# Two GNN layers on one core: batches written out, variance on GpSimd, output formed by VectorE from PSUM

## The diff under test

- The loop is gone: all steps are written out, and semaphores count from zero.
- The statistics of the first norm run one batch further ahead (st1, nm1, rs1 in rings of 3), and the dots for the rows too.
- VectorE only takes the raw statistics (`bn_stats`) and, in the first norm, the mean; GpSimd does the sums, squares and powers of both variances and the split of the exponentials (`e_parts`). The second norm runs in halves of four blocks, from x1 on.
- The output is formed by VectorE: `max(y, 0) + px` straight from PSUM; ScalarE's positive copy and GpSimd's addition are gone. The residual bias `xb` is added in halves.
- The constant bias is set up on GpSimd; the order on TensorE, loads of constants and the small turning matmul change.

```diff
-            with eng.Fori(0, (B - 2) // SLOTS) as k:
-                for j in range(SLOTS):
-                    step(k, j)
...
+            def variance1(b):
+                s = b % X_RING
+                st = st1_sb[s]
+                df, sq, se, ss, v = (dv1_sb[:, i, :] for i in range(5))
+                pool.wait_ge(st1_ready, b + 1)
+                tt(df, st[:, :, 1], st[:, :, 4], ALU.subtract).then_inc(v1_step, 1)
+                tt(ss, st[:, :, 2], st[:, :, 5], ALU.add).then_inc(v1_step, 1)
+                pool.wait_ge(v1_step, 5 * b + 1)
+                tt(sq, df, df, ALU.mult).then_inc(v1_step, 1)
+                pool.wait_ge(v1_step, 5 * b + 3)
+                ts(se, sq, P / 4.0, P * EPS, ALU.mult, ALU.add).then_inc(v1_step, 1)
+                pool.wait_ge(v1_step, 5 * b + 4)
+                tt(v, se, ss, ALU.add).then_inc(v1_step, 1)
+                pool.wait_ge(v1_step, 5 * b + 5)
+                tt(rs1_sb[s][:], v, root_sb[:], ALU.pow).then_inc(rs1_ready, 1)
+
+            def variance2(b, h):
...
+                tt(df, st[:, :, 1], st[:, :, 4], ALU.subtract).then_inc(v2_step, 1)
+                tt(sm, st[:, :, 1:3], st[:, :, 4:6], ALU.add).then_inc(v2_step, 1)
...
+                tt(rs2_sb[s][:, t], v, root_sb[:, t], ALU.pow).then_inc(v2_step, 1)
+                pool.wait_ge(v2_step, n + 8)
+                tt(nb2_sb[s][:, t], nm, rs2_sb[s][:, t], ALU.mult).then_inc(nb2_ready, 1)
...
+            for t in range(B + 1):
+                if 2 <= t:
+                    at(variance1, t + 2)
+                    at(e_parts, t + 1)
+                at(lower_part, t - 1, 1)
+                at(variance2, t, 0)
...
+                else:
+                    at(add_bias, t + 1, 1)
+                    at(add_bias, t + 2, 0)
+                    at(variance2, t, 1)
+                    at(lower_part, t, 0)
...
-                nc.gpsimd.tensor_tensor(out_sb[t.slot][:, blocks, :], px_sb[:, blocks, :], pos_sb[:, blocks, :],
-                                        ALU.add).then_inc(out_ready, 1)
...
                 for u in range(T):
-                    ins = nc.vector.bn_stats(st[:, u, :], src[:, u, :])
-                ins.then_inc(step_sem, 1)
-                dve.wait_ge(step_sem, t.count(per, 1))
-                tt(sm, st[:, :, 1:3], st[:, :, 4:6], ALU.add).then_inc(step_sem, 1)
-                tt(df, st[:, :, 1], st[:, :, 4], ALU.subtract).then_inc(step_sem, 1)
-                dve.wait_ge(step_sem, t.count(per, 2))
-                ts(nm, sm[:, :, 0], -0.5, None, ALU.mult).then_inc(nm_ready, 1)
+                    ins = nc.vector.bn_stats(st[:, u, :], x_sb[b % X_RING][:, u, :])
+                ins.then_inc(st1_ready, 1)
+                dve.wait_ge(st1_ready, b + 1)
+                stt(nm1_sb[s][:], st[:, :, 1], -1.0, st[:, :, 4], ALU.mult, ALU.subtract).then_inc(nm1_ready, 1)
...
+            def finish(b, h):
...
+                stt(out_sb[s][:, half(h), :], y[:, half(h), :], 0.0, px_sb[:, half(h), :], ALU.max, ALU.add).then_inc(out_ready, 1)
...
+            for t in range(B + 2):
+                if 2 <= t:
+                    at(stats1, t + 2)
+                at(g_parts, t)
...
+                else:
+                    at(row_exponents, t + 1)
+                    at(dots, t + 1, 1)
+                    at(column_exponents, t + 1)
+                    at(add_attention, t, 0)
+                    at(column_weights, t + 1)
+                    at(stats2, t, 0)
+                    at(add_attention, t, 1)
+                    at(dots, t + 2, 0)
+                    at(stats2, t, 1)
+                at(finish, t - 2, 0)
+                at(finish, t - 2, 1)
...
-            def positive(t, half):
...
+            for t in range(B + 2):
+                at(row_sums, t)
...
+                at(spread_projection, t)
...
+                at(project, t - 2, 0)
+                at(project, t - 2, 1)
+                at(weighted, t)
+                at(product, t - 1, 0, range(0, HT))
+                at(product, t - 1, 1, range(0, HT))
+                if 2 <= t:
+                    at(column_sums, t + 1)
+                at(product, t - 1, 0, range(HT, T))
+                at(product, t - 1, 1, range(HT, T))
...
+                at(turn_sum, t + 1)
```

More of the change, by code:

```diff
@@ L30, with since @@
 P = 128
-SLOTS = 3
 CHUNKS = 4
 PARTS = 3
-H_SCALE = 4096.0
+ADJ_RING, X_RING, X1_RING, RING = 3, 3, 4, 2
+H_SCALE = 2.0 ** 15
 EPS = 1e-5
+ROOT = float(P) ** 0.5
 PROJ = 16 * 2
-CONSTS = 16 * 2
 LATE = 16 * 2
 WEIGHTS = 16 * 2
[L43 to L63, removed]
+def since(eng, signal, count):
+    if count > 0:
+        eng.wait_ge(signal, count)
 def build(nc, x, adj, w0, w0t, a, bias_a, bias_w, w1t, bias1, alpha, out):
@@ L70, in build, with at, half @@
     UC = T // CHUNKS
-    assert B == 8 and F == P and HT * F == 512
+    assert F == P and HT * F == 512
     x_d = x.rearrange("b (p t) f -> b p (t f)", t=T)
     out_d = out.rearrange("b (p t) f -> b p (t f)", t=T)
+    def at(op, b, *args):
+        if 0 <= b < B:
+            op(b, *args)
+    def half(h):
+        return slice(HT * h, HT * (h + 1))
     with ExitStack() as ctx:
@@ L78, in sb, with ring @@
             return ctx.enter_context(nc.sbuf_tensor(name, shape, dt))
-        def ring(name, shape, dt=F32):
-            return [sb(f"{name}{s}", shape, dt) for s in range(SLOTS)]
+        def ring(name, n, shape, dt=F32):
+            return [sb(f"{name}{s}", shape, dt) for s in range(n)]
         def psum(name, shape):
@@ L87, in sem @@
             return ctx.enter_context(nc.semaphore(name))
[L89 to L98, removed]
         def upper(words, dims, **sizes):
@@ L112, in build @@
[L112 to L116, removed]
+        x_sb = ring("x_sb", X_RING, [P, T, F])
+        xb_sb = ring("xb_sb", RING, [P, T, F])
+        r1_sb = ring("r1_sb", X_RING, [P, T, F])
+        x1_sb = ring("x1_sb", X1_RING, [P, T, F])
+        hi_sb = ring("hi_sb", RING, [P, T, F], F16)
+        lo_sb = ring("lo_sb", RING, [P, T, F], F16)
+        out_sb = ring("out_sb", RING, [P, T, F])
@@ new lines, in build @@
+        h2_sb = sb("h2_sb", [P, T, F])
+        neg_sb = sb("neg_sb", [P, T, F])
+        px_sb = sb("px_sb", [P, T, F])
+        gt_sb = sb("gt_sb", [P, T * P])
+        prod_sb = sb("prod_sb", [P, T, F])
+        st1_sb = ring("st1_sb", X_RING, [P, T, 6])
+        st2_sb = ring("st2_sb", RING, [P, T, 6])
+        nm1_sb = ring("nm1_sb", X_RING, [P, T])
+        rs1_sb = ring("rs1_sb", X_RING, [P, T])
+        rs2_sb = ring("rs2_sb", RING, [P, T])
+        nb2_sb = ring("nb2_sb", RING, [P, T])
@@ L139, in build @@
+        ej_sb = sb("ej_sb", [P, T])
         dots_sb = sb("dots_sb", [P, 2, T])
@@ L178, in build @@
         proj_in = sem("proj_in")
-        const_in = sem("const_in")
+        ba_in = sem("ba_in")
+        bw_in = sem("bw_in")
         late_in = sem("late_in")
         weights_in = sem("weights_in")
[L182 to L188, removed]
@@ L238, in build @@
-        gt_done = counted("gt_done", "pe")
-        y_done = counted("y_done", "pe")
-        def looped(eng, step):
-            with eng.Fori(0, (B - 2) // SLOTS) as k:
-                for j in range(SLOTS):
-                    step(k, j)
+        x_in = [sem(f"x_in{s}") for s in range(X_RING)]
+        adj_in = [[sem(f"adj_in{s}_{c}") for c in range(CHUNKS)] for s in range(ADJ_RING)]
+        out_stored = [sem(f"out_stored{s}") for s in range(RING)]
+        zero_ready, warmed, pick_step, pick_ready = sem("zero_ready"), sem("warmed"), sem("pick_step"), sem("pick_ready")
@@ L267, in step, with load_x @@
[L267 to L272, removed]
+            def load_x(b):
+                since(sp, r1_ready, 2 * (b - X_RING) + 2)
+                since(sp, xb_ready, 2 * (b - X_RING) + 2)
+                sp.dma_start(x_sb[b % X_RING][:].rearrange("p t f -> p (t f)"), x_d[b]).then_inc(x_in[b % X_RING], 16)
@@ L273, in _ @@
+            load_x(0)
+            load_adj(0)
+            sp.dma_start(bw_sb[:], bias_w.unsqueeze(0).broadcast_to((P, F))).then_inc(bw_in, 16)
             sp.dma_start(b1_sb[:], bias1.unsqueeze(0).broadcast_to((P, F))).then_inc(late_in, 16)
-            load_adj(Batch(0, 0), into_used=False)
-            load_x(Batch(0, 1), into_used=False)
-            load_adj(Batch(0, 1), into_used=False)
-            looped(sp, step)
+            for b in range(1, B):
+                load_x(b)
+                load_adj(b)
@@ new lines, in variance2 @@
+            def variance2(b, h):
+                s, n = b % RING, 8 * (2 * b + h)
+                st, t = st2_sb[s][:, half(h), :], half(h)
+                sm = sm2_sb[:, t, :]
+                df, sq, se, v, nm, ss = (dv2_sb[:, i, t] for i in range(6))
+                pool.wait_ge(st2_ready, 2 * b + h + 1)
+                tt(df, st[:, :, 1], st[:, :, 4], ALU.subtract).then_inc(v2_step, 1)
+                tt(sm, st[:, :, 1:3], st[:, :, 4:6], ALU.add).then_inc(v2_step, 1)
+                pool.wait_ge(v2_step, n + 1)
```

(284 more changed lines are left out.)

567 lines of the change are left out of this document (137 added, 430 removed).

## What the kernel has to compute

```python
h = jnp.maximum(_layernorm(x, axis=-1), 0.0)
x = x + _L0_gnn_ref(h, adj, ...)    # attention layer
h = jnp.maximum(_layernorm(x, axis=-1), 0.0)
x = x + _L1_gnn_ref(h, adj, ...)    # adj @ (h @ W.T), bias, PReLU

# layer 0
XW = X @ W; s_j = XW @ a_j; s_i = XW @ a_i
den = exp(s_i[:, :, None] + s_j[:, None, :] + bias_a)
num = A @ den
att = where(num != 0, den / num, 0)
H = A @ (att @ XW) + bias_W
# layer 1
g = adj_mat @ (clip @ W.T) + bias
where(g >= 0, g, prelu_a * g)
```

## Where the time went without the edit

| what | value |
|---|---|
| time, median of 3 | 184.89 us |
| span of the profiled execution | 181.2 us |
| VectorE (DVE) busy | 145.4 us (80%) |
| TensorE (PE) busy | 136.4 us (75%) |
| ScalarE (ACT) busy | 89.4 us (49%) |
| GpSimd (POOL) busy | 84.3 us (47%) |
| DMA, mean | 235 GB/s |
| chain that ended last, by engine | DVE 63%, issue 14%, PE 14%, ACT 4%, DMA 2% |

### One profiled run, no edit

One profiled execution on the slowest core, in us unless ns is written; L12 is line 12 of the kernel. 1 busy time (PEld: TensorE's weight loads), 2 busy tenths in 40 slices (PEclk: granted clock), 3 DMA queues, 4 the chain that ended last, 5 costly groups with the idle time before them and its releaser, 6 DMA issues.

```text
span 181.2 us, 4823 instructions
## 1 busy us (share of the span) xinstructions
PE 136.4 (75%) x1588; PEld 83.9 (46%) x1588; DVE 145.4 (80%) x673; ACT 89.4 (49%) x248; POOL 84.3 (47%) x75
## 2 busy tenths in 40 slices
PE   0111920799799998699889689969979995998980
PEld 0101710664377356534764247624763575354440
DVE  0788798869899999999873989998999986815433
ACT  3500151493493549445860758354944494047232
POOL 3080066068446942693168445684369316240500
PEclk9999999999975699879876996996975999699996
DMA  4799999981995269936993489648472000200023
GB/s 139 294 420 419 421 417 417 423 353 49 380 418 228 119 242 414 383 128 244 402 399 122 154 324 367 263 140 376 148 315 116 0 2 0 116 0 0 35 84 116
DMA packets 8005, 42.51 MB, mean 235 GB/s; under 512 B 1297, under 2 KB 1681, under 8 KB 3889
## 3 DMA queue, kind: packets, MB, share of 16 engines
q1 hardware_dynamic: 6048, 37.88, 52.5%
q10 hardware_dynamic: 1872, 4.27, 6.0%
q0 software_dynamic: 64, 0.13, 0.2%
HBM read 38.08 MB, written 4.19 MB: 233 GB/s over the span
## 4 chain that ended last, share of the span: by engine, by line
DVE 63%; issue 14%; PE 14%; ACT 4%; DMA 2%; DVEq 1%; ACTq 0%
DVE prod_sb L413 17%; DVE st_sb L396 13%; DVE x_sb L476 10%; PE GT L785 8%; DVE gv_sb L454 4%; DVE px_sb L497 3%; DVE gv_sb L458 3%; DMA x_sb<-x 2%; PE Y L798 2%; ACT h_sb L594 2%; PE HS L756 1%; DVE sm_sb L399 1%; PE R L739 1%; PE Q L739 1%; DVE df_sb L400 1%
## 5 line engine op out<-in xcount | busy, mean ns | idle before, releaser
L785 PE MATMUL GT<-adj_sb,hi_sb 128*128 128x512 bf16 x128 | 56.9, 445 | 0.2 <-DVE lo_sb L506 0.2
L785 PE MATMUL GT<-adj_sb,lo_sb 128*128 128x512 bf16 x128 | 56.3, 440 | 0.0
L316 POOL TENSOR_TENSOR out_sb<-px_sb,pos_sb 128x512 f32<-128x512 f32 x14 | 18.3, 1306 | 36.9 <-DVE px_sb L497 31.1
L396 DVE BATCH_NORM_STATS2 st_sb<-x_sb 128x6 f32<-128x128 f32 x128 | 26.3, 278 | 6.0 <-issue 3.6
L413 DVE SCALAR_TENSOR_TENSOR prod_sb<-r_sb,wa_sb 128x128 f32<-128x128 f32 x128 | 30.6, 303 | 0.2 <-issue 0.2
L594 ACT ACTIVATE h_sb<-x_sb,nb_sb,rs_sb 128x128 f32<-128x128 f32 x64 | 26.2, 480 | 1.6 <-POOL nb_sb L307 1.6
L577 ACT ACTIVATE r_sb<-x_sb,nm_sb 128x128 f32<-128x128 f32 x64 | 19.5, 387 | 10.5 <-DVE nm_sb L402 8.0
L798 PE MATMUL Y<-w1t_sb,gt_sb 128*128 128x128 f32 x128 | 19.7, 302 | 4.8 <-ACT gt_sb L608 4.8
L305 POOL TENSOR_TENSOR rs_sb<-v_sb,half_sb 128x8 f32<-128x8 f32 x8 | 13.2, 1648 | 21.6 <-DVE v_sb L490 21.6
L785 PEld LDWEIGHTS GT<-adj_sb,hi_sb 128*128 128x128 f16 x128 | 14.0, 109 | 19.8 <-issue 8.6
L785 PEld LDWEIGHTS GT<-adj_sb,lo_sb 128*128 128x128 f16 x128 | 13.8, 108 | 19.1 <-issue 8.1
(11 more groups left out here) (70 smaller groups left out, 161.8 us busy)
## 6 DMA issues: line engine op xcount, KB each, us to landing
adj_sb<-adj SPq DMA_DIRECT2D x32, 1024.0 KB, 7.0
x_sb<-x SPq DMA_DIRECT2D x8, 512.0 KB, 8.9
out<-out_sb ACTq DMA_DIRECT2D x7, 512.0 KB, 2.7
out<-out_sb ACTq DMA_DIRECT2D x2, 256.0 KB, 2.0
w0t_sb<-w0t ACTq DMA_DIRECT2D x1, 64.0 KB, 4.0
bw_sb<-bias_w SPq DMA_DIRECT2D x1, 64.0 KB, 5.3
w_sb<-w POOLq DMA_DIRECT2D x1, 64.0 KB, 5.6
b_sb<-bias SPq DMA_DIRECT2D x1, 64.0 KB, 6.0
```

The source lines that it names most:

```text
L316: nc.gpsimd.tensor_tensor(out_sb[t.slot][:, blocks, :], px_sb[:, blocks, :], pos_sb[:, blocks, :], ALU.add).then_inc(out_ready, 1)
L396: ins = nc.vector.bn_stats(st[:, u, :], src[:, u, :])
L785: ins = mm(GT[:, h, :], part[t.slot][:, c, :], adj_hi[t.slot][:, HT * h:HT * (h + 1), c, :], start=(c == 0 and part is hi_sb), stop=(c == ...
```

## Timing with the edit

Change in run time: +18.7%.

The changed kernel takes 219.28 us (217.33 to 220.81), against 184.57 us for the kernel before on the same chip: a ratio of 1.187, 95% interval 1.176 to 1.199. It is some 35 us slower. The profiled span is 217.8 us, against 181.2 us.

A forecast was written before the change was run, and what follows sets the result against it. The prediction took VectorE to bound the steady steps, with TensorE's 16.65 us soon the next bound. From 184.89 us it subtracted 10 us over seven steps and 2 us for the loop's turn: about 173 us, range 166 to 183 us.

The forecast's parts named there:

- a shorter step on VectorE: Steady steps: VectorE, busy 18.03 us of 18.90 us, partly held by large GpSimd operations, would save about 1.5 us net per step.
- The prediction's contrary case: Steady steps: chains of small dependent operations fill GpSimd, products come late, step 19.5 us, kernel about 189 us; chance of slower 0.13.
- 1.5 us less per step: Steady step: net of VectorE time removed (2.1, 1.0, 1.0 us) and added (1.6 us output, 1.0 us holds elsewhere).
- the small 128x8 scaling behind the statistics: L402 on VectorE, held at 2.30 us while GpSimd adds the bias: about 2.1 us per step would go.
- The two output operations per step: Output formed on VectorE: two added operations, each near 0.75 us, about 1.6 us per step with their waits.
- The 128x8 operation that had taken 938 ns in the mean: L454 on VectorE, held at 1.17 us while GpSimd forms the output: 1.0 us per step would go.
- The loop's turn: Turn of the steady-step loop: 3.93 us of empty issue goes, 2 us counted because other engines run ahead meanwhile.
- seven shorter steps: Steady steps: about 1.5 us saved in each of seven, taken as 10 us in all.

## Looking back

### Why the prediction was wrong

**The main cause.** The prediction said 173 us, from a shorter step on VectorE. The changed kernel took 219.28 us because its statistics wait for x, and x waits, by way of the queue, for the product that those statistics hold up. With the load of x queued one place earlier and nothing else altered, the changed kernel took 180.32 us; with the queue left alone and the statistics moved from the head to the end of the step, 191.58 us. Either end of the loop, cut by itself, takes away most of the loss.

**How the loop closes.** SyncE loads in the order x of b, adj of b, x of b+1. In step t of the changed kernel TensorE does the weighted sums of batch t and the large product of t-1. adj of t+1 waits for the slot that the product of t-2 frees at the end of step t-1. x of t+2 stands behind that adj. The change lets the statistics run a batch ahead, which puts those of t+2 at the head of step t, in front of g, the weights for the weighted sums of batch t; TensorE, which takes its work in order, does the weighted sums of t and then the product of t-1, which frees the slot for the next adj. So one turn of the loop is one step: 14.98 us from the statistics to the end of the product, 0.94 us of issue and 12.32 us until x has landed make the 28.2 us of the measured step. In the kernel before, the statistics of j+2 stood in step j (the product of j), the x had been issued 25 us ahead of its use, and the product of the step did not wait for those statistics. With x put behind the adj of its own batch in that kernel, x came late there too, but the statistics of j+2 stood ahead only of the product of j+1, one step on (VectorE's second norm of j+1 and TensorE's weighted sums of j+2 lie between): a turn through two steps, and the kernel went from 185.31 to 187.17 us, in one run. The step count of that turn is read from the program's order; no run measured it alone.

**Why 12 us for half a megabyte.** x is 512 KB. The product runs both output halves over the first four blocks and then both over the last four, so both halves of an adj slot come free within some 2 us, at the end of the step; four loads of 1 MB are issued at once (2.63 us of issue from 111.15 us, where the kernel before took 5.57 us from 63.84 us) and x behind them. At the 421 to 425 GB/s that the page's fullest slices move, the 4.7 MB of adj and x would by estimate take 11.2 us. The Trainium skill, "DMA: Bandwidth & Descriptors", section "Queues, rings and completion order", states that on each DMA engine descriptors are consumed in ring order; the trace is in keeping with that: x, issued last, landed 12.32 us after its issue.

**The step of the prediction that failed.** It added up engine work within a step, 1.5 us less of it, and took every transfer as early enough. The runs showed a closed loop in its place: the three steps in which x came 13 to 14 us late, from the weighted sums of batch 2 to those of batch 5, took 85.4 us where the kernel before took 58.4 us. The page before gave no sign of a wait: VectorE waited 2.1 us for x in all, once. But the change moved the use of x one step forward and left its place in the queue; the question "which wait ends ahead of this load, and in which step" was not asked. The prediction's contrary case, GpSimd filled by chains of small operations up to a step of 19.5 us, named another cause, and with 189 us fell far short.

**What was right, by size.** The sum counted 1.5 us less per step. With x in time the step fell from 18.90 to 15.95 us, 2.95 us less, twice as much, and VectorE's busy time in a step from 18.03 us to 15.34 to 15.60 us: the work and holds that leave VectorE weighed more than what came. One term was read too large: the small 128x8 scaling behind the statistics, held beside GpSimd's bias addition, was counted with 2.1 us in each of seven steps, 15 us; in the kernel before it takes 2.3 us for four of the eight batches and 0.17 us for the others, 8.5 us of holding in all. The two output operations per step, put at 0.75 us each, took 0.69 us. The 128x8 operation that had taken 938 ns in the mean, beside GpSimd's output addition, takes 0.17 us in the changed kernel in all batches but the first (1.08 us). Other operations of VectorE became longer: the residual (448 against 397 ns) and the dots (317 against 303 ns). The loop's turn was put at 2 us; with the loop of the kernel before written out and nothing else changed, the kernel took 180.91 us, 2.6 to 4.9 us less. The Trainium skill, "Runtime: NRT & Kernel Launch", section "Instruction fetch mechanics", states that a taken branch whose target is outside the fetched pages stalls until the page is brought in; the 3.93 us of empty issue at the turn, gone in the written-out kernel, agree with that, though no row names the fetch.

**What was left out.** The sum counted seven shorter steps and put the beginning at nothing. The beginning became longer, with the wait for x or without it. TensorE's weighted sums of batch 2 in the kernel before, in the changed kernel, and in the changed kernel with x queued earlier (start, us):

```profile
55.59 1.87 PE L739 MATMUL Q<-g_sb,adj_sb 128*128 128x3 bf16 x64 [0.26 <-DVE g_sb L465]
```

```profile
72.92 1.85 PE L601 MATMUL Q<-g_sb,adj_sb 128*128 128x3 bf16 x64 [3.72 <-DVE g_sb L372]
```

```profile
70.68 1.77 PE L603 MATMUL Q<-g_sb,adj_sb 128*128 128x3 bf16 x64 [0.73 <-DVE g_sb L374]
```

With x queued earlier, 15.1 us are lost up to here. The five steps from here to the weighted sums of batch 7 take 80.25 us in place of 96.35 us, and the rest 1.9 us less; that is why this kernel is so little under the kernel before. The changed kernel loses 17.3 us up to here and 27.0 us in the three steps with the long waits; the two steps behind them and the rest give 7.8 us back.

In the changed kernel the chain that ended last runs on GpSimd alone from 21.70 to 32.88 us and from 42.38 to 52.05 us: variances of the first batches, one small operation after the other, the residual bias, and from 46.6 to 50.9 us the bias of layer 1, in front of the first batch's lower part, for which TensorE waits 4.3 us in the middle of its first product. In the kernel before VectorE prepared that bias from 17.1 to 19.5 us, while TensorE was at its first row sums. None of these was moved alone, so what each costs is open.

**The clock.** In the stretch from 98.00 to 102.89 us, the end of a wait of 11.55 us and the weighted sums behind it, TensorE's granted clock was 0.50, the level of 1.2 GHz. The first 16 of the product's 32 matmuls then took 5.74 us at 0.62 in the mean, the last 16 took 3.73 us at 1.00, the level of 2.4 GHz; the whole step had 0.74. With x in time the steps had 0.92 to 0.96. The slow half makes about 2 us of each 28.2 us step: a consequence of the wait that lengthens the turn of the loop, and not what closes it.

### What to carry to other kernels

When work is moved ahead by a step, follow its input back through the queue that carries it: a load that needs nothing can still stand behind one that waits for a slot, and then it comes no earlier than that slot. Look for closed loops, use to slot to queue to use, and count in how many steps they come round; one that comes round in one step adds its transfer time to every step, here 12.32 us of 28.2, even though DMA was busy for only half of the step. On engines that run in program order, a wait at the head of a step costs everything behind it, so put what depends on the latest transfer last, or queue its load ahead of the slot-bound ones. And a sum over steady steps leaves out the beginning: here the chains of small operations moved to GpSimd went with 15 us lost before the first steady step.

### What was not expected of the hardware

- VectorE's time held by GpSimd is slack of a kind: with x queued later in the kernel before, VectorE waited 18.3 us for it, but the small scaling behind its statistics fell from 705 to 172 ns in the mean, and the kernel took 1.9 us longer, in one run.
- A power on GpSimd over 128x4 elements took 1.09 us in the mean, over 128x8 elements 1.65 us: doing the second norm in halves makes two of 1.09 us, 0.54 us more, besides the doubled chain of small operations near 0.25 us each.
